# Three of ten layer 1 steps in rounded halves, and the first field on the middle partitions

**Profiler page.** How to read it: one execution, slowest core, us unless ns; L and a number is a source line. 1 busy time by engine, 2 the same in 40 slices (tenths; PEclk the granted TensorE clock), 3 DMA queues, 4 the chain that set the end, 5 groups by cost and what they waited for, 6 DMA issues and landing times.

```text
span 852.6 us, 8821 instructions
## 1 busy us (share of the span) xinstructions
PE 789.4 (93%) x2546; PEld 443.2 (52%) x2546; DVE 627.0 (74%) x512; ACT 356.5 (42%) x539; POOL 512.4 (60%) x400
## 2 busy tenths in 40 slices
PE   1038999999999999999999999999999999999997
PEld 1025555555555555555555555555655556555554
DVE  3026788877587788887887787877887878876674
ACT  0025444444544434444544444554544445444421
POOL 6767705776677756877567767777567773333210
PEclk9999999999999999999999999999999999999999
DMA  6009999999899998999999999999989988999992
GB/s 195 7 10 225 231 241 244 246 232 216 203 224 233 225 216 200 228 228 226 219 215 228 228 223 208 230 231 218 241 201 230 242 202 208 235 229 209 228 217 49
DMA packets 65805, 177.38 MB, mean 208 GB/s; under 512 B 17422, under 2 KB 22798, under 8 KB 65655
## 3 DMA queue, kind: packets, MB, share of 16 engines
q1 hardware_dynamic: 55799, 174.55, 89.1%
q0 software_dynamic: 9984, 2.58, 2.9%
HBM read 174.43 MB, written 2.63 MB: 208 GB/s over the span
## 4 chain that ended last, share of the span: by engine, by line
PE 82%; POOL 10%; issue 5%; DMA 1%; ACT 1%; DVE 1%; POOLq 0%; DVEq 0%; ACTq 0%
PE psum L756 55%; PE psum L766 9%; POOL rows L424 7%; PE psum L738 6%; PE psum L773 5%; POOL zl L429 2%; PE psum L713 2%; PE psum L731 2%; PE psum L789 2%; PE psum L721 1%; DMA rows<-tbl_dram,ids_now 1%; PE psum L781 1%; PE psum L685 0%; ACT zh L611 0%; ACT squares L610 0%
## 5 line engine op out<-in xcount | busy, mean ns | idle before, releaser
L756 PE MATMUL psum<-products,w 128*128 128x512 f32 x1216 | 552.6, 593 | 2.1 <-DVE products L496 2.1
L496 DVE TENSOR_TENSOR products<-products,psum 128x1024 f32<-128x1024 f32 x320 | 379.6, 1218 | 62.9 <-DMA products<-x_dram 56.9
L424 POOL DMA_INDIRECT rows<-tbl_dram,ids_now x312 | 311.2, 997 | 121.1 <-issue 93.6
L756 PEld LDWEIGHTS psum<-products,w 128*128 128x128 f32 x1216 | 230.6, 190 | 229.5 <-issue 201.2
L429 POOL TENSOR_TENSOR zl<-squares,zh 128x1024 fp32r<-128x1024 f32 x84 | 201.0, 2394 | 178.6 <-ACT zh L611 173.8
L610 ACT ACTIVATE squares<-psum 128x1024 f32<-128x1024 f32 (+1 forms) x128 | 117.3, 917 | 86.9 <-PE psum L738 86.5
L611 ACT ACTIVATE zh<-psum 128x1024 fp32r<-128x1024 f32 (+1 forms) x128 | 117.1, 915 | 0.0
L738 PE MATMUL psum<-xsel,sel 104*128 104x512 f32 (+1 forms) x224 | 111.5, 568 | 1.9 <-DVE xsel L486 1.9
L513 DVE TENSOR_TENSOR zh<-products,zh 64x512 fp32r<-64x512 f32 x32 | 67.2, 2098 | 60.3 <-ACT zh L617 60.0
L635 ACT ACTIVATE maps<-psum 128x512 f32<-128x512 f32 x32 | 19.1, 597 | 179.7 <-PE psum L756 169.4
L766 PE MATMUL psum<-zh,w0h 128*128 128x512 f32 x192 | 81.8, 426 | 0.2 <-ACT zh L611 0.2
(11 more groups left out here) (48 smaller groups left out, 338.0 us busy)
## 6 DMA issues: line engine op xcount, KB each, us to landing
products<-x_dram SPq DMA_DIRECT2D x640, 256.0 KB, 7.4
rows<-tbl_dram,ids_now POOLq DMA_INDIRECT x312
x_dram<-xrows SPq DMA_DIRECT2D x32, 80.0 KB
w<-w_dram SPq DMA_DIRECT2D x1, 1280.0 KB, 9.3
top<-top_dram SPq DMA_DIRECT2D x2, 512.0 KB, 10.5
squares<-w0a_dram SPq DMA_DIRECT2D x1, 448.0 KB, 3.2
products<-w0b_dram SPq DMA_DIRECT2D x1, 448.0 KB, 4.1
maps<-sel_dram SPq DMA_DIRECT2D x1, 364.0 KB
```

The costliest lines, as they stand in the source:

```text
L424: pool.indirect_dma_start(rows[:, f * DIM:(f + 1) * DIM], None, tables[f], bass.IndirectOffsetOnAxis(ap=ids_now[:, f:f + 1], axis=0)).then ...
L496: dve.tensor_tensor(to, to, hid[:, tile % 2:tile % 2 + 1, :].to_broadcast([P, PAIR, COLS]), ALU.mult).then_inc(multiplied, 1)
L756: ins = pe.matmul(acc[tile % 2], w1[:, c + n, :], products[:, prod(e), n * COLS:(n + 1) * COLS], start=(opens(e) and n == 0), stop=(closes ...
```

**Timings so far.**

| | before |
|---|---|
| device time, median of 3 | 854.36 us |
| profiled execution | 854.4 us, span 852.6 us |
| TensorE products | 789.4 us (93%) |
| DVE | 627.0 us (74%) |
| GpSimd (POOL) | 512.4 us (60%) |
| ScalarE (ACT) | 356.5 us (42%) |
| granted TensorE clock | 0.998 |
| DMA, mean over the span | 177.38 MB, 208 GB/s |
| float32 products of layer 1 (L756) | 552.6 us, 1216 records |
| products of rounded halves of layer 0 (L766, L773) | 81.8 + 76.0 + 69.9 us |
| DVE low half of the doubled field (L513) | 32 times, mean 2098 ns |
| DVE low half of the rest (L507) | 32 times, mean 1820 ns |

**Reference program.**

```python
z0 = jnp.einsum('bid,bjd->bdij', x0, x0).reshape(B, D, F0 * F0)          # F0 = 39, D = 16
cur0 = jax.nn.relu(jnp.einsum('bdk,kl->bld', z0, W0))                    # 128 maps
next_h, direct0 = jnp.split(cur0, 2, axis=1)                             # 64 and 64
z1 = jnp.einsum('bid,bjd->bdij', x0, next_h).reshape(B, D, F0 * Fk)      # 39 * 64
cur1 = jax.nn.relu(jnp.einsum('bdk,kl->bld', z1, W1))
z = jnp.sum(jnp.concatenate([direct0, cur1], axis=1), axis=-1)
h = jnp.maximum(jnp.concatenate([z, dense_ctx], axis=1) @ W_top1 + b_top1, 0.0)
h = jnp.maximum(h @ W_top2 + b_top2, 0.0)
y = h @ W_top3
```

**Change tried.** Three of the nine two-chunk steps of a tile become a kind "V": ScalarE rounds the product to a high half, DVE subtracts to get the low half, and TensorE does six float32r products with weights that are split at the start (w1h, w1l). The first of the two fields in a chunk goes to partitions 32 to 95, and the second to 0 to 31 and 96 to 127, so that a step is loaded with three transfers instead of two, and the rows of the weights are placed to match. The order of events is new; the rest of layer 0 comes first and opens the accumulation. Low halves stand ahead of the multiplications in DVE's order, the sums over dimensions are put at fixed events of a tile, the row store is issued three events later, the low products of layer 0 come three events after the high ones and those of layer 1 one event after, and there are 10 product buffers instead of 8, 8 high halves and 4 low halves instead of 5 and 5.

```diff
+QUARTER = P // 4
+SPREADS = ((QUARTER, NEXT, 0), (0, QUARTER, 1), (P - QUARTER, QUARTER, 1))
...
-TILE_EVENTS = "FF0F0H0RFFTFFFF"
-FIRST_EVENTS = "FFZFZHZRFFTFFFF"
+TILE_EVENTS = "FFR0F0F0FVTVHVF"
+FIRST_EVENTS = "FFRZFZFZFVTVHVF"
...
-AHEAD = {"F": 0, "H": 0, "0": 1, "Z": 1, "R": 1, "T": 2}
-LAYER0, LAYER1, SPLITS, TOWER = "0ZR", "FH", "0ZRH", "MNY"
-HEAD_EVENTS = [("T", 0)] + [("Z", 0)] * 2 + [("T", 1), ("Z", 0), ("R", 0)] + [("-", None)] * 3
+AHEAD = {"F": 0, "H": 0, "V": 0, "0": 1, "Z": 1, "R": 1, "T": 2}
+LAYER0, LAYER1, WHOLE, TOWER = "0ZR", "FHV", "0ZV", "MNY"
+HEAD_EVENTS = [("T", 0), ("R", 0), ("Z", 0), ("Z", 0), ("T", 1), ("Z", 0)] + [("-", None)] * 3
...
-NSPLIT = 5
+NSPLIT = 8
+NLOW = 4
 NSQ = 4
-NPROD = 8
+NPROD = 10
...
+ROUND_LEAD = 3
 LOW_LEAD = 1
-LOW_LAG = 2
+LAG0 = 3
+LAG1 = 1
 SPREAD_LEAD = 6
-STORE_LAG = 0
+STORE_LAG = 3
...
+DIRECT_PARTS, DIRECT_LAST = [(2, 4), (2, 6)], (3, 1)
+CUR_PARTS, CUR_LAST = [(3, 3), (3, 5)], (0, 2)
...
-GATHER_AT = 36
+GATHER_AT = 37
...
+        w1h = sb("w1h", [P, len(split_chunks), PAIR, MAPS], F32R)
+        w1l = sb("w1l", [P, len(split_chunks), PAIR, MAPS], F32R)
...
             if events[e][0] == "F":
                 engine.wait_ge(native_done, through("native", e, i))
+            elif events[e][0] == "V":
+                wait_low(engine, e, i)
             else:
-                engine.wait_ge(split_done, through("splits", e, i))
+                wait_split(engine, e, i)
...
-                for h in range(2):
-                    if h and closes(e) and tile + 1 < TILES:
+                for at, n, h in SPREADS:
+                    if at == P - QUARTER and closes(e) and tile + 1 < TILES:
...
-                    sp.dma_start(products[h * NEXT:h * NEXT + NEXT, prod(e), :].rearrange("p (n c) -> p n c", n=PAIR),
-                                 src.partition_broadcast(NEXT)).then_inc(spread[prod(e)], 16)
+                    sp.dma_start(products[at:at + n, prod(e), :].rearrange("p (n c) -> p n c", n=PAIR),
+                                 src.partition_broadcast(n)).then_inc(spread[prod(e)], 16)
...
             def low1(e, i):
+                was = user_before(e, "whole", NLOW)
+                if was is not None:
+                    wait_split(dve, was, i)
+                dve.wait_ge(rounded, through("rounds", e, i))
+                dve.tensor_tensor(zl[:, lo(e), :], products[:, prod(e), :], zh[:, half(e), :].bitcast(F32),
+                                  ALU.subtract).then_inc(low_v, 1)
...
-                if kind_of(e + MULT_LEAD) in tuple(LAYER1):
-                    multiply(e + MULT_LEAD, i)
                 if kind_of(e + LOW_LEAD) == "Z":
                     low0(e + LOW_LEAD, i)
                 if kind_of(e + LOW_LEAD) == "R":
                     low_rest(e + LOW_LEAD, i)
                 if kind_of(e + LOW_LEAD) == "H":
+                    low_last(e + LOW_LEAD, i)
+                if kind_of(e + LOW_LEAD) == "V":
                     low1(e + LOW_LEAD, i)
+                if kind_of(e + MULT_LEAD) in tuple(LAYER1):
+                    multiply(e + MULT_LEAD, i)
...
+            def sums(e, i):
...
+                if (q, at) in DIRECT_PARTS:
+                    sum_part(0, NEXT, DIRECT_PARTS.index((q, at)), b, i, direct_ready, direct_part)
...
+            def round_high(e, i):
+                act.wait_ge(multiplied, through("steps1", e, i))
+                wait_halves(act, e, i)
+                act.copy(zh[:, half(e), :], products[:, prod(e), :]).then_inc(rounded, 1)
...
+            def high1(e, i):
+                _, tile, c = events[e]
+                pe.wait_ge(rounded, through("rounds", e, i))
+                for n in range(PAIR):
+                    for w in (w1h, w1l):
+                        pe.matmul(acc[tile % 2], w[:, split_chunks.index(c), n, :],
+                                  zh[:, half(e), n * COLS:(n + 1) * COLS], start=False, stop=False)
+
+            def low1(e, i):
+                _, tile, c = events[e]
+                wait_low(pe, e, i)
+                for n in range(PAIR):
+                    ins = pe.matmul(acc[tile % 2], w1h[:, split_chunks.index(c), n, :],
+                                    zl[:, lo(e), n * COLS:(n + 1) * COLS], start=False, stop=False)
+                ins.then_inc(split1_done, 1)
...
+    p = np.arange(P)[:, None]
+    field = np.arange(CH1)[None, :] + CH1 * (np.abs(2 * p + 1 - P) > NEXT)
+    field[field >= FIELDS] = HALF
+    w1_at = field * NEXT + p % NEXT
```

More of the change, by code:

```diff
@@ L195, in build @@
     counted = {"fills": "T" + LAYER0 + TOWER, "slots": "T" + LAYER0 + TOWER, "copies": "T", "steps0": LAYER0,
-               "splits": SPLITS, "steps1": LAYER1, "native": "FH", "rounds": "H", "low_v": "ZRH", "low_p": "0"}
+               "splits": LAYER0 + "HV", "whole": WHOLE, "splits0": LAYER0, "splits1": "HV", "steps1": LAYER1,
+               "native": "FH", "rounds": "HV", "low_v": "ZRHV", "low_p": "0"}
     upto = {}
@@ L204, in build @@
     assert not (a_block["slots"] % SLOTS or a_block["splits"] % NSPLIT or a_block["steps0"] % NSQ
-                or a_block["steps1"] % NPROD)
+                or a_block["steps1"] % NPROD or a_block["whole"] % NLOW)
+    split_chunks = sorted({c for kind, _, c in events if kind == "V"})
     def through(name, e, i):
@@ L214, in build @@
         last[layer, tile] = e
-        if kind == "H":
+        if kind in "HV":
             split_of[tile] = e
@@ L228, in half, with lo @@
         return (upto["splits"][e] - 1) % NSPLIT
+    def lo(e):
+        return (upto["whole"][e] - 1) % NLOW
     def sq(e):
@@ L257, in build @@
         zh = sb("zh", [P, NSPLIT, WIDE], F32R)
-        zl = sb("zl", [P, NSPLIT, WIDE], F32R)
+        zl = sb("zl", [P, NLOW, WIDE], F32R)
         w0h = sb("w0h", [P, CH0, MAPS], F32R)
@@ L311, in build @@
         low_p = sem("low_p")
-        split_done = sem("split_done")
+        split0_done = sem("split0_done")
+        split1_done = sem("split1_done")
         native_done = sem("native_done")
@@ L344, in wait_low, with wait_split @@
                 engine.wait_ge(low_v, through("low_v", e, i))
+        def wait_split(engine, e, i):
+            if events[e][0] in LAYER0:
+                engine.wait_ge(split0_done, through("splits0", e, i))
+            else:
+                engine.wait_ge(split1_done, through("splits1", e, i))
         def wait_read(engine, e, i):
@@ L349, in wait_read, with wait_halves, tile_slot @@
                 engine.wait_ge(native_done, through("native", e, i))
-            else:
-                engine.wait_ge(split_done, through("splits", e, i))
+            elif events[e][0] == "V":
+                wait_low(engine, e, i)
+            else:
+                wait_split(engine, e, i)
+        def wait_halves(engine, e, i):
+            was = user_before(e, "splits", NSPLIT)
+            if was is not None:
+                wait_split(engine, was, i)
         def kind_of(e):
             return events[e][0] if 0 <= e < n_ev else None
+        def tile_slot(e):
+            if e < head:
+                return -1, -1, -1
+            b, at = min((e - head) // per_block, BLOCKS), e - head
+            at -= b * per_block
+            for q, kinds in enumerate(block_events()):
+                if at < len(kinds):
+                    return b, q, at
+                at -= len(kinds)
+            return b, QUARTERS, at
         def dims_of(which, tile):
@@ L427, in low0 @@
             def low0(e, i):
+                was = user_before(e, "whole", NLOW)
+                if was is not None:
+                    wait_split(pool, was, i)
                 pool.wait_ge(squared, through("steps0", e, i))
-                pool.tensor_tensor(zl[:, half(e), :], squares[:, sq(e), :], zh[:, half(e), :].bitcast(F32),
+                pool.tensor_tensor(zl[:, lo(e), :], squares[:, sq(e), :], zh[:, half(e), :].bitcast(F32),
                                    ALU.subtract).then_inc(low_p, 1)
@@ L493, in multiply @@
                 uses = sum(k in LAYER1 and prod(x) == prod(e) for x, (k, _, _) in enumerate(events[:e + 1]))
-                dve.wait_ge(spread[prod(e)], 32 * uses + i * (32 * a_block["steps1"] // NPROD))
+                dve.wait_ge(spread[prod(e)], 48 * uses + i * (48 * a_block["steps1"] // NPROD))
                 to = products[:, prod(e), :].rearrange("p (a b) -> p a b", a=PAIR)
@@ L499, in low0 @@
             def low0(e, i):
+                was = user_before(e, "whole", NLOW)
+                if was is not None:
+                    wait_split(dve, was, i)
                 dve.wait_ge(squared, through("steps0", e, i))
-                dve.tensor_tensor(zl[:, half(e), :], squares[:, sq(e), :], zh[:, half(e), :].bitcast(F32),
+                dve.tensor_tensor(zl[:, lo(e), :], squares[:, sq(e), :], zh[:, half(e), :].bitcast(F32),
                                   ALU.subtract).then_inc(low_v, 1)
@@ L510, in low1, with low_last @@
             def low1(e, i):
```

(75 more changed lines are left out.)

**Predicted.** The prediction took TensorE to bound the kernel: 33 us saved by split steps would end it at about 822 us, and load stalls of about 5 us made it 827 us, 80% range 817 to 848.

**Outcome.** New time over old: 1.0679, so slower.

The changed kernel took 912.3 us (median; 911.45 to 916.57) against 854.5 us before, a ratio of 1.0679 with a 95% interval of 1.0659 to 1.0699. The profiled execution has a span of 910.9 us.

The account below looks back on a forecast made before the run.

Parts of the forecast that it names:

- The step price: TensorE, layer 1: a float32 product costs 0.86 us, a rounded one 0.23 us; splitting a two-chunk step saves 0.34 us.
- the forecast's 1.0 us a tile: TensorE: 0.34 us saved a step, three split steps a tile; 33 us over 32 tiles.
- The price of DVE's new subtraction: DVE: 1.2 us per split step, 3.7 us a tile, 117 us in all.
- a gain: DVE: low halves of the rest and of the doubled field no longer wait for GpSimd, easing its load; no size given.
- 93% busy by its sum: DVE: the new subtractions take it from about 80% busy to some 93%, less waits for GpSimd saved.
- the loads are the tight place: DMA loads: share 0.99 at 218 GB/s already; most of the needed rate can be had, with stalls of about 5 us.
- the 228 GB/s that the forecast asked for: DMA loads: a tile of 23.1 us instead of 24.1 needs about 4% more, some 228 GB/s.
- the moved sums and the later store are off the path: Sums over dimensions and row store: moving them was taken to cost nothing on the path; no size given.
- The strongest way to the other side: Loads limited to 220 GB/s and three smaller transfers worse than two: TensorE waits, about 860 us; slower overall 0.12.
- the 822 us of the forecast's sum: Whole kernel: the end after TensorE's 33 us saving, if nothing else came to bind; about 822 us.

**Why the prediction was wrong.**

The forecast was 827 us, some 27 us faster; the kernel became 58 us slower. **The main cause is a collision of DVE and GpSimd on the path to TensorE: with GpSimd's subtraction cut to 8 of 1024 columns, and nothing else touched, the kernel took 870.6 us instead of 912.3, so 41.7 of the 57.8 us went.** The new DVE subtraction of a tile's first split step began while GpSimd still had its third subtraction to do or to finish, took up to 4.1 us instead of 1.22, and made everything behind it in DVE's order late; TensorE then stood still for low halves, 46.6 us in all.

- **The step price, 1.72 us for a float32 step and 1.38 us for a split one, was right in kind and nearly in size.** In the changed kernel the four high products and the next start still lie 0.23 us apart. An interval between transposes of 26.12 us less the gaps in its starts (2.20 + 0.41 + 0.89 us where a wait is recorded, and 0.12, 0.11 and 0.12 us in the starts behind them) is 22.27 us, against 23.25 us before, which is the forecast's 1.0 us a tile. Where no gap has to be taken off, it is a little less: with GpSimd's work cut and the low products two events behind the high ones, TensorE waited for nothing in the tile behind the one with the tower's work, and that tile took 21.98 us, against 22.80 us before. The saving was there, and it was the smaller term.
- **The price of DVE's new subtraction, 1.2 us per split step, is the step that failed.** The 1.2 us were those of six early subtractions, made while GpSimd did none. In the changed kernel the 96 subtractions took 1.775 us in the mean, 53 us more than alone, and this excess fell on 21 of them: each of these ended 1.08 or 1.09 us after one of GpSimd's subtractions ended, as if it had waited that one out. With GpSimd's part cut to 8 columns all 96 took 1.22 us. The page before already showed the price: DVE's half of the doubled field took 2098 ns, and 690 ns once it no longer met GpSimd. The forecast used that only as a gain. The Trainium skill (SBUF — State Buffer, section Who interferes with whom) says that a DVE instruction with two SBUF inputs contends with a GpSimd instruction that reads SBUF; the traces agree, with up to 4.1 us beside GpSimd's subtraction and 1.22 us without it. DVE's multiplication has one input in PSUM, and it kept to 1213 ns.
- **A busy share was used where a latency decides.** The forecast asked whether DVE's work fits, 93% busy by its sum. That adds 117 us as a share of the whole kernel (14%) to a share of a 100 us stretch (about 80%). By the tile, 82% of 24.3 us and 3.7 us more are 23.6 us of work in 23.3 us; only what the two other low halves gave back (2098 to 690 ns and 1820 to 683 ns, 2.5 us a tile) brings it to 90%. DVE was 77% busy in the changed kernel and still made TensorE wait, because the order gives a low half one event of slack. With two events of slack, and every collision left in place, the kernel took 878.5 us: 34 us of lateness no longer reached TensorE. With the gathers moved out from between GpSimd's subtractions, all work kept, it took 890.3 us, with the excess down from 53 to 28 us.
- **That the loads are the tight place was wrong.** DVE's 45.8 us of waiting for loads fell to none, and the share of the DMA engines between 300 and 400 us fell from 0.99 to 0.86. A share near 1 had been read as a limit, though TensorE had not waited at it. The loads can also run at more than the 228 GB/s that the forecast asked for: with GpSimd's work cut and two events of slack, three tiles in a row (331.97 to 399.67 us) ran at 237 GB/s and a share of 0.91, with TensorE busy for 67.11 of the 67.70 us. Without the split steps, at a rate like that of before (205 and 208 GB/s), the load queue's packets took 81.1% of the span instead of 89.1%. The layout is a likely reason, but it was not run apart from the three transfers and the 10 buffers. By the port table of the Trainium skill (SBUF — State Buffer, section Door 1, the DMA port swizzle) partitions 0 to 63 reach half of the ports and 32 to 95 reach all; that fits the fall from 89.1% to 81.1% and does not prove it.
- **That the moved sums and the later store are off the path is not settled.** With the split steps taken out and all else of the change kept, the kernel took 866.0 us, 11.5 us more than before. Its plain tiles take 23.26 us as before, so this lies in the tiles with the tower and in the first block. There TensorE waited 8.4 us in all for the low half of the doubled field, 0.5 us before; the change, which the forecast did not price, takes the products with it one event after the high ones instead of two. In a tile with the tower its rounding stands in ScalarE's order behind the ReLUs of layer 0, before which ScalarE was idle for 5.82 us, waiting for TensorE. Which part of the change makes this, the sums and the store or another, was not tried.
- **The strongest way to the other side** was named as loads at their limit, 860 us. The side was right and the mechanism was not, so the side was luck.

The lateness and the slack are not separate sums: cutting GpSimd's work gives 41.7 us, a second event of slack 33.9 us, and both 50.1 us, each against the 912.3 us. What then remains, 862.2 us against the 822 us of the forecast's sum, is partly shown: TensorE waits 19.0 us for ScalarE's roundings, and in the tower's tile the third rounding stands behind the tower's activations. Behind that wait the granted clock fell to 1.2 GHz in five of six such tiles, which took 31.1 us where the sixth, which kept 2.4 GHz, took 29.3: some 9 us in all (5 x 1.8). The rest stays open, and so does the cause of the 11.5 us.

An idea that fell: that the subtraction at the head of DVE's order blocks multiplications that could run. With the multiplications first, DVE's idle time for the roundings fell from 58.1 to 40.7 us, and the kernel took 919.8 us.

**What to carry to other kernels.**

Before giving DVE an operation with two SBUF inputs, look at what GpSimd does at that moment: price the operation by its slowest record next to GpSimd, not by one that was alone. Where a saving on the bounding engine hangs on a chain over three others, count the events of slack and the longest record of each link; busy shares do not show it. And a DMA share near 1 is not a limit until the engine that takes the data is seen to stop for it.

**What the runs showed of the hardware.**

A gather between GpSimd's subtractions matters twice. It delays the next subtraction by some 1.1 us (from 401.27, the end of the one before, to 402.41), and DVE's subtraction that began during one (401.80, with the gather at 401.43 to 402.39) ended only after the subtraction that GpSimd began behind it (402.41 to 404.79). So it went in 17 of the 21 long ones. GpSimd's spans in a profile are rough, so the order of the two within a microsecond is not shown. With the gathers moved out from between the subtractions, GpSimd's third one began 0.6 to 1.0 us before DVE's in all 21, and DVE's took 2.5 to 2.9 us.

A stall can also bring the clock down. In the trace of the changed kernel the wait of 2.04 us before 197.52 us is followed by a stretch at a mean granted clock of 0.57, most of it at the lower level, 1.2 GHz; behind the like wait at 410.17 us the clock stayed at 1.00, 2.4 GHz (us; busy PE; clock, DMA share, GB/s; answered for TensorE alone):

```profile
194.00:198.00 4.00, 1.96 (x9) 1.00 0.92 252
198.00:202.00 4.00, 4.00 (x11) 0.57 0.97 248
202.00:206.00 4.00, 4.00 (x13) 1.00 1.04 250
```

What this costs depends on what follows. In the changed kernel six tiles had such a stretch behind a wait of 2.0 us; two tiles, with and without one (us; busy PE; clock, DMA share, GB/s):

```profile
506.96:533.27 26.31, 24.29 (x77) 0.94 0.74 206
376.46:402.58 26.12, 23.08 (x77) 1.00 0.90 209
```

The six took 26.14 to 26.39 us, and six like tiles that kept the clock 26.07 to 26.12, so about 1 us is lost in all: a TensorE that is slower for a while no longer waits for the tile's later low halves (1.0 us in the second tile, none in the first). So the mean granted clock, 0.987 against 0.998 before, is no measure of the loss here. With GpSimd's work cut and the low products two events late, where nothing else waits in the tile, a like fall cost 1.7 to 1.8 us each time (31.06 to 31.12 us against 29.32).
